# A two-pass recurrent kernel: wait values kept in carried registers, and a loop end moved

**Trace summary.** How to read it: one execution, slowest core, us unless ns; L and a number is a source line. 1 busy time by engine, 2 the same in 40 slices (tenths; PEclk the granted TensorE clock), 3 DMA queues, 4 the chain that set the end, 5 groups by cost and what they waited for, 6 DMA issues and landing times.

```text
span 4428.7 us, 336421 instructions
## 1 busy us (share of the span) xinstructions
PE 4372.4 (99%) x131196; PEld 3968.0 (90%) x131196; DVE 4196.2 (95%) x24625; ACT 2286.8 (52%) x9363; POOL 2717.1 (61%) x6154
## 2 busy tenths in 40 slices
PE   8999999999999999999998999999999999999999
PEld 7888888888888888888887999999999999999998
DVE  8999999999999999999998999999999999999999
ACT  5666666666666666666654444444444444444444
POOL 6777777777777777777773444444444444444444
PEclk9999999999999999999998999999999999999999
DMA  3333333333333333334334555555555555554554
GB/s 110 115 116 123 115 116 123 115 115 121 117 115 120 119 115 120 119 115 121 118 123 129 129 132 128 128 132 128 128 133 128 128 133 128 128 133 129 127 133 115
DMA packets 169275, 544.13 MB, mean 123 GB/s; under 512 B 31644, under 2 KB 38060, under 8 KB 169260
## 3 DMA queue, kind: packets, MB, share of 16 engines
q1 hardware_dynamic: 169260, 543.93, 44.3%
HBM read 405.24 MB, written 138.56 MB: 123 GB/s over the span
## 4 chain that ended last, share of the span: by engine, by line
DVE 52%; PE 21%; issue 20%; DMA 3%; DVEq 2%; SPq 1%; ACT 0%; ACTq 0%; PEldq 0%
DVE vec_bank L525 12%; DVE gated L448 8%; DVE state L538 7%; DVE a_new L532 6%; DVE vec_bank L455 5%; DVE gated L519 5%; DVE vec_bank L464 5%; DVE h L475 4%; PE r_bank_a L561 4%; PE r_bank_b L561 3%; DMA logits<-logit_rows 2%; PE logit_bank L623 2%; PE z_bank_b L569 2%; PE z_bank_a L569 2%; PE c_bank_a L561 1%
## 5 line engine op out<-in xcount | busy, mean ns | idle before, releaser
L331 POOL TENSOR_TENSOR a_kept<-attn_rest,state 128x128 f32<-128x128 f32 x2048 | 933.6, 456 | 1173.6 <-DVE state L538 1139.0
L314 POOL TENSOR_TENSOR kept<-z_gate,h 128x128 f32<-128x128 f32 x2048 | 933.6, 456 | 533.8 <-ACT z_gate L360 512.0
L304 POOL TENSOR_TENSOR prod<-h,qw 128x128 f32<-128x128 f32 x2050 | 934.6, 456 | 0.0
L569 PE MATMUL r_bank_a<-x,weights 64*64 64x128 f32 x8200 | 881.7, 290 | 12.8 <-ACT r_gate L389 7.1
L569 PE MATMUL r_bank_b<-x,weights 64*64 64x128 f32 x8192 | 892.8, 295 | 0.0
L569 PE MATMUL z_bank_a<-x,weights 64*64 64x128 f32 x8200 | 853.9, 283 | 0.0
L569 PE MATMUL z_bank_b<-x,weights 64*64 64x128 f32 x8192 | 843.3, 283 | 0.0
L623 PE MATMUL logit_bank<-prod,row_sum 64*64 64x128 f32 x8208 | 798.5, 270 | 8.6 <-ACT logit_rows L349 5.0
L464 DVE SCALAR_TENSOR_TENSOR vec_bank<-vec_bank,z_rest 128x64 f32<-128x64 f32 x4096 | 735.9, 225 | 0.4 <-issue 0.3
L475 DVE TENSOR_TENSOR h<-vec_bank,kept 128x64 f32<-128x64 f32 x4096 | 721.3, 218 | 0.0
L389 ACT ACTIVATE r_gate<-r_bank_a 128x128 f32<-128x128 f32 x1024 | 284.0, 277 | 837.5 <-PE r_bank_a L561 837.5
(11 more groups left out here) (119 smaller groups left out, 17857.4 us busy)
## 6 DMA issues: line engine op xcount, KB each, us to landing
x<-in_keys_t SPq DMA_DIRECT2D x512, 256.0 KB, 3.7
gru_outputs<-h SPq DMA_DIRECT2D x256, 512.0 KB, 2.9
x<-gru_outputs SPq DMA_DIRECT2D x512, 256.0 KB, 3.7
attn<-attention SPq DMA_DIRECT2D x512, 256.0 KB, 3.9
logits<-logit_rows SPq DMA_DIRECT2D x258, 8.0 KB
time_rows<-logits SPq DMA_DIRECT2D x2, 896.0 KB, 7.0
attention<-time_rows SPq DMA_DIRECT2D x2, 896.0 KB, 5.5
weights<-in_weight_columns SPq DMA_DIRECT2D x2, 176.0 KB, 3.7
```

Source lines behind the costliest of these rows:

```text
L304: nc.gpsimd.tensor_tensor(prod[:, (s - 1) % BODY, gcols(g)], h_at(s - 1)[:, gcols(g)], qw[:, gcols(g)], ALU.mult).then_inc(prod_ready[g], 1)
L314: nc.gpsimd.tensor_tensor(kept[:, g], z_gate[:, g], h_at(s - 1)[:, gcols(g)], ALU.mult).then_inc(kept_ready[g], 1)
L331: nc.gpsimd.tensor_tensor(a_kept[:, s % 2, gcols(g)], attn_rest[:, s % 2, gcols(g)], state[:, (s - 1) % 2, gcols(g)], ALU.mult).then_inc(a ...
L569: last = nc.tensor.matmul(dst[lanes(half)], weights[lanes(1 - half), w], moving[lanes(1 - half)], start=start, stop=False, skip_group_chec ...
```

**Timings so far.**

| what | value |
|---|---|
| time, median of 3 | 4429.84 us |
| the profiled execution's own time | 4430.53 us |
| its span in the profile | 4428.7 us |
| TensorE busy | 4372.4 us (99%) |
| VectorE busy | 4196.2 us (95%) |
| ScalarE busy | 2286.8 us (52%) |
| GpSimd busy | 2717.1 us (61%) |
| chain that ended last: VectorE / TensorE / issue | 52% / 21% / 20% |

**Reference program.**

```python
def gru_step(h, x):                       # x = keys @ Wx + b_in, per time step
    rec = h @ Wh + b_rec
    xz, xr, xh = split(x, 3); rz, rr, rh = split(rec, 3)
    z, r = sigmoid(xz + rz), sigmoid(xr + rr)
    return z * h + (1 - z) * relu(xh + r * rh)

outs = scan(gru_step)                     # 1024 steps
attn = softmax(sum(outs * (queries @ W_att.T), -1), over=time)

def agru_step(h, x, a):                   # x = outs @ Wx + b
    xr, xc = split(x, 2); rr, rc = split(h @ Wh, 2)
    c = relu(xc + sigmoid(xr + rr) * rc)
    return (1 - a) * h + a * c            # 1024 steps; the last state is the result
```

**Modification.** Four things are changed. VectorE's and TensorE's wait values no longer come from t0: they are held in registers that are set once before a loop and raised by an addition as the loop goes on. The semaphores r_ready and ar_ready are split by the parity of the step, so that each can be lowered by half a body while the other is in use; VectorE's extra wait and increment at the top of a body are gone. TensorE's second loop is cut at another place: it now ends behind the two products of group a's new part, and the first pair of them stands ahead of the loop. The stores of the logits are issued ahead of the store of the first half of the outputs.

```diff
@@ SP, first loop
                 for b in range(2):
                     sp.wait_ge(x_used, k * BODY + CHUNK * (b + 1))
                     load_x(keys, k + 1, b)
+                    if b == 0:
+                        store_logits(k)
                     store_outs(k, b)
-                store_logits(k)
@@ VectorE, first loop
             def gru_gated(due, s, g):
-                if s == 0:
-
-                    dve.wait_ge(r_summed[g], due)
-                    dve.sem_inc(bodies_begun, 1)
                 dve.wait_ge(rh_summed[g], due)
-                dve.wait_ge(r_ready[g], s + 2)
+                dve.wait_ge(r_ready[g][s % 2], by_parity(s))
...
+            def next_count(s):
+                dve.reg_add(counts[(s + 1) % 2], counts[s % 2], 1)
+
+            dve.reg_mov(counts[0], 2)
+            dve.reg_mov(filled, 16)
+            with dve.Fori(0, T, BODY):
-            with dve.Fori(0, T, BODY) as t0:
-                stored = t0 * ONES + 16
                 for s in range(BODY):
-                    due = t0 + (s + 2)
+                    due = counts[s % 2]
                     for g in GROUPS:
                         gru_gated(due, s, g)
                         gru_cand(due, s, g)
+                        if g == 1:
+                            next_count(s)
                         gru_new(due, s, g)
-                        gru_h(due, stored, s, g)
+                        gru_h(due, filled, s, g)
+                        if g == 0 and s == CHUNK:
+                            dve.reg_add(filled, filled, 16)
@@ VectorE, second loop
             def agru_gated(due, s, g):
-                if s == 0:
-
-                    dve.wait_ge(ar_summed[g], due)
-                    dve.sem_inc(bodies_begun, 1)
-                dve.wait_ge(ar_ready[g], s + 2)
+                dve.wait_ge(ar_ready[g][s % 2], by_parity(s))
                 dve.wait_ge(rc_summed[g], due)
...
-            with dve.Fori(0, T, BODY) as t0:
-                pairs = t0 * PAIRS + 32
-                done = t0 + 1
+            with dve.Fori(0, T, BODY):
                 for s in range(BODY):
-                    due = t0 + (s + 2)
+                    due, done = counts[s % 2], counts[(s + 1) % 2]
...
                     agru_cand(due, s, 1)
-                    agru_new(due, pairs, s, 1)
-                    done = due
+                    if s == CHUNK:
+                        dve.reg_add(filled, filled, 32)
+                    next_count(s)
+                    agru_new(due, filled, s, 1)
@@ TensorE, first loop
-            with pe.Fori(0, T, BODY) as t0:
-                full, loads = count(0, t0, BODY), [count(1, t0 * PAIRS, 32), count(2, t0 * PAIRS, 64)]
+            copied, loads = counts[:2]
+            pe.reg_mov(copied, BODY)
+            pe.reg_mov(loads, 32)
+            with pe.Fori(0, T, BODY):
...
-                        pe.wait_ge(r_ready[o], seen_by_pe(s, o))
+                        pe.wait_ge(r_ready[o][(n - 1) % 2], by_parity(n - 1))
@@ TensorE, second loop
+            agru_state(0, 0, 0)        # wait for new's candidate, r_bank, x's part, c_bank
+            with pe.Fori(0, T, BODY):
-            with pe.Fori(0, T, BODY) as t0:
-                soon = count(0, t0, 1)
-                loads = [count(2, t0 * PAIRS, 32 * (BODIES + 1)), count(3, t0 * PAIRS, 32 * (BODIES + 3))]
                 for s in range(BODY):
-                    due, soon = soon, count((s + 1) % 2, t0, s + 2)
-                    for g in GROUPS:
...
+                    agru_ahead(0, s, s)      # kept parts and x's part of the other group
+                    pe.reg_add(count[(s + 1) % 2], count[s % 2], 1)
+                    agru_state(1, s, s + 1)
+                    agru_ahead(1, s, s + 1)
+                    agru_state(0, (s + 1) % BODY, s + 1 if s < BODY - 1 else 0)
```

More of the change, by code:

```diff
@@ L29, in recurrent_attention_kernel @@
     ROW0 = BODY
-    PAIRS, ONES = 32 // BODY, 16 // BODY
+    PAIRS = 32 // BODY
     outs_dram = nc.dram_tensor("gru_outputs", (BODIES, 2, P, CHUNK, COLS), F32).ap()
@@ L56, in part_sems, with parity_sems @@
             return [[sem(f"{name}_{'ab'[g]}{part}") for part, _ in PARTS] for g in GROUPS]
+        def parity_sems(name):
+            return [[sem(f"{name}_{'ab'[g]}_{('even', 'odd')[parity]}") for parity in range(2)] for g in GROUPS]
         weights = sb("weights", [P, 11, U])
@@ L110, in recurrent_attention_kernel @@
         xr_summed, xz_summed, xh_summed = sems("xr_summed"), sems("xz_summed"), sems("xh_summed")
-        r_ready, z_ready, zr_ready = sems("r_ready"), sems("z_ready"), sems("z_rest_ready")
+        z_ready, zr_ready = sems("z_ready"), sems("z_rest_ready")
         gated_ready, cand_ready, new_ready = part_sems("gated_ready"), part_sems("cand_ready"), part_sems("new_ready")
         kept_ready, prod_ready = sems("kept_ready"), sems("prod_ready")
-        h_last, x_last, bodies_begun = sems("h_last"), sem("x_last"), sem("bodies_begun")
+        h_last, x_last = sems("h_last"), sem("x_last")
         outs_stored = [sem("outs_stored_0"), sem("outs_stored_1")]
@@ L126, in recurrent_attention_kernel, with by_parity @@
             sems(name) for name in ("axr_summed", "axc_summed", "ar_summed", "rc_summed"))
-        ar_ready, rest_ready = sems("ar_ready"), sem("rest_ready")
+        rest_ready = sem("rest_ready")
         agated_ready, acand_ready = sems("agated_ready"), sems("acand_ready")
-        anew_ready = [[sem(f"anew_ready_{'ab'[g]}{parity}") for parity in range(2)] for g in GROUPS]
+        r_ready, ar_ready, anew_ready = parity_sems("r_ready"), parity_sems("ar_ready"), parity_sems("anew_ready")
         s_ready, akept_ready = sems("s_ready"), sems("akept_ready")
         out_stored, table_loaded = sem("out_stored"), sem("table_loaded")
-        FIRST = BODY + 1
+        FIRST, HALF = BODY + 1, BODY // 2
         def seen_by_pe(s, g):
             return s + 2 if g == 0 else (s + 1 if s else FIRST)
+        def by_parity(s):
+            return s % BODY // 2 + 1
         ANEW = [s // 2 + 1 + s % 2 for s in range(BODY)]
@@ L338, in _ @@
                 act.sem_inc(zr_ready[g], FIRST)
-                for q in (r_ready[g], ar_ready[g]):
-                    act.sem_inc(q, (1, FIRST)[g])
+            act.sem_inc(r_ready[1][1], HALF)
+            act.sem_inc(ar_ready[1][1], HALF)
             act.sem_inc(rest_ready, 1)
@@ L357, in _ @@
                         act.wait_ge(r_summed[g], due)
-                        nc.scalar.activation(r_gate[:, g], r_bank[g][:, 0:GC], ACT.Sigmoid).then_inc(r_ready[g], 1)
+                        nc.scalar.activation(r_gate[:, g], r_bank[g][:, 0:GC], ACT.Sigmoid).then_inc(r_ready[g][s % 2], 1)
                         act.wait_ge(z_summed[g], due)
@@ L388, in _ @@
                         act.wait_ge(ar_summed[g], due)
-                        nc.scalar.activation(r_gate[:, g], r_bank[g][:, 0:GC], ACT.Sigmoid).then_inc(ar_ready[g], 1)
+                        nc.scalar.activation(r_gate[:, g], r_bank[g][:, 0:GC], ACT.Sigmoid).then_inc(ar_ready[g][s % 2], 1)
                         if g == 0:
@@ L431, in _ @@
                 nc.vector.memset(a_new[:, 1, gcols(g)], 0.0).then_inc(anew_ready[g][1], 1)
-                dve.sem_inc(anew_ready[g][1], BODY // 2)
+                dve.sem_inc(anew_ready[g][1], HALF)
                 if g == 1:
-                    dve.sem_inc(anew_ready[g][0], BODY // 2)
+                    dve.sem_inc(anew_ready[g][0], HALF)
             nc.vector.memset(state[:, 1, gcols(0)], 0.0).then_inc(s_ready[0], 1)
@@ L460, in gru_new @@
                 for part, c in PARTS:
-                    dve.wait_ge(cand_ready[g][part], (due, s + 2)[part])
+                    dve.wait_ge(cand_ready[g][part], (due, s % BODY + 2)[part])
                     if part == 0:
-                        dve.wait_ge(zr_ready[g], s + 2)
+                        dve.wait_ge(zr_ready[g], s % BODY + 2)
                     nc.vector.scalar_tensor_tensor(new[:, c], cand[:, c], 0.0, z_rest[:, g, c],
@@ L473, in gru_h @@
                         if g == 0 and s % CHUNK == 0:
-                            dve.wait_ge(outs_stored[s // CHUNK], stored)
+                            dve.wait_ge(outs_stored[s // CHUNK % 2], stored)
                     last = nc.vector.tensor_tensor(h_at(s)[:, gcols(g)][:, c], new[:, c], kept[:, g, c], ALU.add)
                 last.then_inc(h_ready[g], 1)
-            with dve.Fori(0, T, BODY) as t0:
-                stored = t0 * ONES + 16
+            counts = [dve.alloc_register(f"dve_count_{i}") for i in range(2)]
+            filled = dve.alloc_register("dve_filled")
+            def next_count(s):
[3 more added lines that the diff above has]
+            with dve.Fori(0, T, BODY):
                 for s in range(BODY):
-                    due = t0 + (s + 2)
+                    due = counts[s % 2]
                     for g in GROUPS:
@@ L528, in agru_new @@
                 cand, _ = vec_parts(g)
-                dve.wait_ge(acand_ready[g], s + 2)
```

(94 more changed lines are left out.)

**Effect.** Faster: a run takes 3.2% less time than it did.

The changed kernel takes 4285.77 us (median of 4 runs, 4285.42 to 4286.2), against 4428.43 us for the kernel before in the same comparison: a ratio of 0.9678, 95% interval 0.9661 to 0.9695. That is 142.7 us less. The predicted time was 4352 us, and the range ended at 4300 us.

A forecast was written before the change was run, and what follows sets the result against it. VectorE, nearly without idle time inside a turn, was taken to lose time at the tops of both loops. 4430 - 32 (first loop) - 38 (second) - 8 (additions) = 4352 us, 8 times in 10 between 4300 and 4412.

The forecast's parts named there:

- the term for the register addition of each step: Each step's register addition moves into the shadow of a dependent pair of operations; 8 us allowed.
- The ceiling: Most the change could give: the whole of VectorE's two waits at the loop tops, 120 us, plus a little per step.
- The tops of the bodies: VectorE's waits at the top of both loops, about 0.46 us a turn each, first loop's gap read as VectorE's own sequencer.
- the term for the first loop: Top of the first loop: about half of the 0.49 us gap goes, 0.25 us a turn, 32 us in all.
- The second loop's top: Second loop's turn: TensorE's loop end moved beside queued work and VectorE's instructions removed, 0.30 us a turn, 38 us.
- TensorE's loop end: Second loop: it delays the product of new's candidate, costing up to 0.24 us a turn, some of it ordinary signalling.
- The way to the other side: Carried addition before the new state's product stalls VectorE 0.03 us in 2,048 steps, 61 us; only 30 us return; near 4460 us; slower 0.08.

**Why the prediction was wrong.**

The direction and the main actor, VectorE's own instruction stream, were right; the time of 4352 us was 66 us too high, and 4285.77 us lies below the range. The main cause of the outcome, point by point:

- **The main cause is a register addition that held the last wait.** In the kernel before, the addition that makes VectorE's wait value for a step of the second loop stood behind the wait for the reset gate, in 7 of 8 steps, and was itself the instruction that waited for it. The gate is what ends last there, so group a's gating product, which could only follow the addition, started about 0.08 us late, and with it the recurrence. Putting the addition back at just that place in the changed kernel gave 4347.73 us, 62 us of the 142.7 us; in the kernel before, taking it from there alone gave 68 us. Ahead of the waits the same addition costs at most 2.8 us more than where the change has it. It is the gate's wait that counts and not the adding: with no addition there, but the two waits written the other way round, so that a bare wait instruction took the gate's wait off the product, the changed kernel took 4340.74 us, 55 us more.
- **The step that failed** was the term for the register addition of each step: it was seen that it moves into the shadow of two dependent operations, and 8 us were allowed. It measured 62 us, and those 54 us are most of the 66 us. The trace of the kernel before had it: an inner gating product of group a started 0.29 us behind the start of the new part ahead of it where group b's started 0.20 us behind, and 0.11 us behind the gate's end. Only the listed idle times were summed.
- **The ceiling was wrong for the same reason.** The idle time at the tops of the bodies, 120 us in all, was taken for nearly all that the change could give. A late start that only closes the overlap of two records is not idle time by the profile. And 15 us of the 120 us were two single waits at the starts of the loops, so that 105 us recurred.
- **The tops of the bodies** were read rightly as VectorE's own sequencer. The share of the parts was a guess of one half, and the term for the first loop, 32 us, measured 47.3 us. Nearly all of that is the extra wait on the reset sum with its increment: put back alone in both loops, they cost 44.3 us in the first part and 14.3 us in the second loop, 58 us together. The 3 us that are left of the first part are all that its register work and the earlier store of the logits, which was not run alone, can have given if the parts add up. The jump and the rest still leave 0.22 us and 0.19 us a body.
- **The second loop's top** was put at 38 us; the 97.8 us that this loop gave, less the 59.1 us that the addition costs in it, are 38.7 us. That the size is right is in part luck: TensorE's loop end, counted with up to 0.24 us a body, is worth 2 us in the whole kernel. With it put back the kernel took 4287.72 us, and VectorE's idle time stayed at 35.3 us; VectorE's own top hid it. In its place stand 14.3 us of the extra wait and some 23 us (97.8 - 59.1 - 14.3 - 1.0) that no run put back alone. The trace has two register operations of VectorE there that the change takes away, and what follows is read from it, not from a run of their own. One stood at the top of the body: the first gating product followed group b's last new part by 0.70 us, and by 0.61 us with only the extra wait put back into the changed kernel, 11 us over 128 bodies. The other stood ahead of group a's first new part and held the wait for the candidate that it is made from: the two started 0.42 us apart, and 0.33 us apart without it, 12 us.
- **The way to the other side**, an addition in front of the new part's product that stalls each step by 0.03 us, happened in the first loop and was paid for: that gap is 0.29 us after (1002.04 to 1002.33) where it was 0.26 us, and the gap ahead of group a's gating product fell from 0.29 us to 0.27 us. Inner steps of the first loop take 2.16 us before and after. In the second loop's inner steps the same gap was 0.33 us before and after.

The Trainium skill says on its page "Perfetto Trace Analysis", section "Per-engine timelines", that an instruction of the sequencer alone waits in the sequencer, which takes up the next instruction only when it is done, while an instruction of VectorE waits in a queue and leaves the sequencer free. By that rule an addition that carries a wait keeps the product behind it from being taken up, and the runs agree: 62 us with the addition holding the gate's wait, at most 2.8 us with it ahead. That the addition is such an instruction is read from the trace: it starts 0.03 us behind the gate's end, and the product starts 0.08 us behind it.

**What to carry to other kernels.**

Look at which wait ends last, and let it stand on the very instruction that needs it: make the register of a later wait before the first wait, look in the compiled program for an addition that was put there on its own, and write the wait that ends last first, if the compiler keeps the first on the instruction as it did here. Compare the start-to-start gaps of twin instructions (two groups, two parities) rather than idle times alone; a gap of 0.29 us beside one of 0.20 us was worth more here (62 us) than all the listed idle time that the change took away (some 50 us). A wait that has long been satisfied, with an increment that nobody reads, is not free at the top of a loop: two of each a body cost 0.35 us in the first loop and 0.11 us in the second.

**What the runs showed that was not expected.**

The order of two waits ahead of one VectorE instruction is worth 55 us here: with the gate's wait first and the sum's second the product waits for the gate itself and starts 0.04 us behind the gate's end; the other way round an instruction of its own waits for the gate, and the product starts about 0.10 us behind it. The Trainium skill says on the page "Perfetto Trace Analysis", section "Identifying Dependency Chains", that an instruction with several waits may get extra instructions ahead of it that carry some of them. The runs bear that out: the swap in the kernel before gave 337317 instructions instead of 336421, 896 more, which is 7 for each of 128 bodies, the waits that the additions had carried.

The chain that ended last is given, in the page of the changed kernel, almost wholly to TensorE:

```profile
PE 99%; DMA 0%; DVE 0%; SPq 0%; issue 0%; ACT 0%; ACTq 0%; DVEq 0%; PEldq 0%
```

Before it gave VectorE 52%. Yet changes to VectorE's waits and additions alone moved the changed kernel by 55 to 62 us, and a change to TensorE's loop end by 2 us. With both engines nearly full, the chain's engine does not tell which one a change has to spare.
